# TensorE's order in a state-space scan: rows made a pair of states ahead of the sums

### Which function is being tuned?

```python
delta_A   = exp(einsum('bld,dn->bldn', delta, A))
delta_B_x = einsum('bld,bln,bld->bldn', delta, B_p, gate)
h = a * h + bx                                  # scan over l, for each b, d and n
y = einsum('lbdn,bln->bld', hs, C_p)            # sum over the 16 states n
```

### Which lines change?

For every odd n, TensorE now does `feed` (rows of states n+4 and n+5) first, and then the sums of states n-1 and n, each followed by its preparation. The same matmuls are issued with the same waits. The loops of groups 0 to 2 become one, and the last group follows the same order.

```diff
--- before.py
+++ after.py
@@ -1182,9 +1182,9 @@
                         spread_b(q, n, S_BANK + side(n))
 
                 def feed(q, n):
-                    if n % 2:
-                        fill_odd(q + (n + TURN_LAG) // N, (n + TURN_LAG) % N)
-                        spread_b(q + (n + B_LAG) // N, (n + B_LAG) % N)
+
+                    fill_odd(q + (n + TURN_LAG) // N, (n + TURN_LAG) % N)
+                    spread_b(q + (n + B_LAG) // N, (n + B_LAG) % N)
 
                 def sum_states(q, n, first):
                     k = q * N + n
@@ -1230,15 +1230,12 @@
                 fill_odd(0, 3)
                 spread_b(0, 4)
                 pe.wait_ge(gate_ready, GROUPS)
-                for n in range(N):
-                    sum_states(0, n, True)
-                    prepare(0, n)
-                    feed(0, n)
-                for q in range(1, GROUPS - 1):
-                    for n in range(N):
-                        sum_states(q, n, False)
-                        prepare(q, n)
+                for q in range(GROUPS - 1):
+                    for n in range(1, N, 2):
                         feed(q, n)
+                        for m in (n - 1, n):
+                            sum_states(q, m, q == 0)
+                            prepare(q, m)
 
                 def y_rows(q):
 
@@ -1267,25 +1264,26 @@
                                       start=True, stop=True)
                     m.then_inc(out_rows_made, 1)
 
-                for n in range(N):
-                    if n == ROWS_FROM:
-                        pe.wait_ge(yT_ready, GROUPS - 1)
-                        pe.wait_ge(router_copied, 2)
-                    if ROWS_FROM <= n < ROWS_FROM + ROWS_STEPS:
-                        for i in range(C // ROWS_STEPS):
-                            m = old_rows((n - ROWS_FROM) * (C // ROWS_STEPS) + i)
-                        m.then_inc(rows_made, 1)
-                    if n == N - 3:
-                        pe.wait_ge(bx_ready, GROUPS * len(PLAIN))
-                        pe.wait_ge(u_copied, GROUPS)
-                        y_rows(0)
-                        y_rows(1)
-                        through_out_gate(0)
-                    sum_states(GROUPS - 1, n, False)
-                    if n % 2 and n + TURN_LAG < N:
+                for n in range(1, N, 2):
+                    if n + TURN_LAG < N:
                         fill_odd(GROUPS - 1, n + TURN_LAG)
-                    if n % 2 and n + B_LAG < N:
+                    if n + B_LAG < N:
                         spread_b(GROUPS - 1, n + B_LAG)
+                    for m in (n - 1, n):
+                        if m == ROWS_FROM:
+                            pe.wait_ge(yT_ready, GROUPS - 1)
+                            pe.wait_ge(router_copied, 2)
+                        if ROWS_FROM <= m < ROWS_FROM + ROWS_STEPS:
+                            for i in range(C // ROWS_STEPS):
+                                r = old_rows((m - ROWS_FROM) * (C // ROWS_STEPS) + i)
+                            r.then_inc(rows_made, 1)
+                        if m == N - 3:
+                            pe.wait_ge(bx_ready, GROUPS * len(PLAIN))
+                            pe.wait_ge(u_copied, GROUPS)
+                            y_rows(0)
+                            y_rows(1)
+                            through_out_gate(0)
+                        sum_states(GROUPS - 1, m, False)
                 pe.wait_ge(yvar_ready, 1)
                 y_rows(2)
                 through_out_gate(1)
```

### What does the profiler show before the change?

The page is one execution under the profiler, slowest core; times in us unless marked ns, Lnnn a source line. Parts: engine busy times, 40 slices in busy tenths (PEclk is TensorE's granted clock), DMA queues, the critical chain, the costliest instruction groups (busy, mean ns, idle before and its releaser), DMA issues.

```text
span 430.6 us, 10184 instructions
## 1 busy us (share of the span) xinstructions
PE 391.0 (91%) x2668; PEld 306.7 (71%) x2669; DVE 294.9 (68%) x774; ACT 237.2 (55%) x626; POOL 276.5 (64%) x271
## 2 busy tenths in 40 slices
PE   8679999999999799999989989993799999999990
PEld 6349999999999344443533435672499999999990
DVE  4765655555556968979879979889655555555564
ACT  3635444444444459975958958139454444444430
POOL 2147777777734213896888879767477767777341
PEclk9869999999999999998999999998899999999996
DMA  7953111111233006644454545001221111112125
GB/s 255 382 194 91 51 47 43 51 49 45 45 119 93 19 0 191 202 146 145 149 146 144 162 141 153 2 2 49 68 57 46 51 43 46 46 44 43 43 101 195
DMA packets 21598, 41.97 MB, mean 97 GB/s; under 512 B 4605, under 2 KB 6148, under 8 KB 21312
## 3 DMA queue, kind: packets, MB, share of 16 engines
q1 hardware_dynamic: 16576, 32.29, 23.4%
q0 software_dynamic: 4992, 9.32, 7.9%
HBM read 34.12 MB, written 8.39 MB: 99 GB/s over the span
## 4 chain that ended last, share of the span: by engine, by line
PE 66%; DVE 10%; issue 8%; POOL 7%; DMA 4%; ACT 3%; POOLq 0%; DVEq 0%; SPq 0%; ACTq 0%
PE ps L1034 32%; PE ps L1059 15%; PE ps L1195 6%; POOL shared L617 5%; PE ps L1029 2%; PE ps L1104 2%; DMA xg<-xn_rows,get_i 1%; PE ps L1168 1%; DVE ring_space L1639 1%; DMA gate<-expert_rows 1%; PE ps L1175 1%; PE ps L958 1%; POOL xn L594 1%; PE ps L984 1%; DVE x L1556 1%
## 5 line engine op out<-in xcount | busy, mean ns | idle before, releaser
L1034 PE MATMUL ps<-xT,w_now 128*128 128x128 f32 x1248 | 152.6, 275 | 0.9 <-ACT xT L717 0.7
L1034 PEld LDWEIGHTS ps<-xT,w_now 128*128 128x128 f32 x1248 | 145.8, 192 | 1.7 <-ACT xT L717 1.1
L1515 DVE TENSOR_TENSOR hidden<-ps,hidden 128x256 f32<-128x256 f32 x156 | 59.0, 420 | 84.8 <-PE ps L1034 84.7
L565 POOL DMA_INDIRECT expert_rows<-ysb,put_i x78 | 80.3, 1030 | 48.2 <-DVE ysb L1523 25.7
L734 ACT ACTIVATE hidden<-ps 128x256 f32<-128x256 f32 x156 | 51.3, 381 | 105.7 <-PE ps L1034 105.6
L557 POOL DMA_INDIRECT xg<-xn_rows,get_i x78 | 80.6, 1033 | 41.9 <-issue 15.2
L1059 PE MATMUL ps<-w_down,hidden 128*128 x624 | 82.0, 275 | 0.0
L617 POOL TENSOR_TENSOR shared<-ring_space,w_now 128x512 f32<-128x512 f32 x48 | 60.5, 1270 | 29.4 <-DVE ring_space L1639 15.1
L1059 PEld LDWEIGHTS ps<-w_down,hidden 128*128 128x128 f32 x624 | 75.7, 192 | 0.0
L1195 PE MATMUL ps<-shared,consts 128*128 128x512 f32 x128 | 67.6, 633 | 6.1 <-POOL shared L617 6.0
L727 ACT COPY w_now<-w_gate_up 128x512 f32 x78 | 48.1, 620 | 6.4 <-issue 6.4
(11 more groups left out here) (197 smaller groups left out, 423.3 us busy)
## 6 DMA issues: line engine op xcount, KB each, us to landing
w_now<-c_rows SPq DMA_DIRECT2D x48, 256.0 KB, 3.3
w_gate_up<-in_experts SPq DMA_DIRECT2D x8, 512.0 KB, 8.9
shared<-c_rows SPq DMA_DIRECT2D x16, 256.0 KB, 3.6
xn_rows<-xn SPq DMA_DIRECT2D x8, 256.0 KB, 4.3
w_down<-in_experts SPq DMA_DIRECT2D x1, 2048.0 KB, 11.9
ring_space<-expert_rows SPq DMA_DIRECT2D x2, 1024.0 KB, 5.0
xg<-xn_rows,get_i POOLq DMA_INDIRECT x78, 2.7
expert_rows<-ysb,put_i POOLq DMA_INDIRECT x78, 2.3
```

Of the source, the lines that this page charges most:

```text
L565: pool.indirect_dma_start(out=y_dram[l], in_=ysb[:, t % RING, :], in_offset=None, out_offset=bass.IndirectOffsetOnAxis(ap=put_i[:, t:t + 1 ...
L1034: m = pe.matmul(ps[:, bank, f * P:(f + 1) * P], w_now[:, slot % W_SLOTS, first + f * P:first + (f + 1) * P], xT[:, slot % X_SLOTS, :], sta ...
L1515: dve.tensor_tensor(hact[:, slot % H_SLOTS, half], ps[:, UP_BANK[slot % 2], half], gelu[:, slot % 2, half], ALU.mult).then_inc(hact_done, 1)
```

### How long did it take before?

| | before |
|---|---|
| median of the timed runs | 432.86 us |
| the profiled execution | 432.42 us |
| its span | 430.6 us |
| TensorE matmul busy | 391.0 us (91%) |
| VectorE busy | 294.9 us (68%) |
| GpSimd busy | 276.5 us (64%) |
| ScalarE busy | 237.2 us (55%) |
| scans (L1639), 63 of them in two groups | 38.4 + 37.4 us, 1.20 us each |
| sums over states (L1195), 2 records each | 67.6 us |
| GpSimd's products (L617), 48 of them in one group | 60.5 us, 1.27 us each |

### What was expected?

The prediction took VectorE as the busiest real chain in the scans, with TensorE close behind. Three groups were to lose 0.8 us net each, the last none: 432.9 + 3 x 0.8 = 435.3 us, between 429.5 and 439.5.

### What happened to the run time?

Change in run time: +2.1%.

The changed kernel took 442.62 us, the median of 4 runs (440.1 to 446.9), against 432.52 us before (431.44 to 433.69): the ratio is 1.0214, with a 95% interval of 1.0154 to 1.0274. One execution, 446.9 us, was left out of the ratio as disturbed; the median of the three that count is 441.72 us, 9.2 us over the kernel before. So the change is slower; whether by more than 2% the interval leaves open. 435.3 us had been forecast, with 439.5 us as the upper end.

What follows compares the result with a forecast made beforehand.

Steps and rivals of the forecast that it cites:

- the 2 us wait at each start of a group goes, with 1.1 to 1.7 us net gained: At group starts: state 1's row goes ahead of the sums and transposes, ending VectorE's wait; 1.1 to 1.7 us gained per group.
- 0.7 us of waiting for sum 15: At group starts: TensorE holds back sums 12 to 15, so VectorE's addition of y waits about 0.7 us.
- B and C come about 2.7 us later and ScalarE stalls that long: Mid-group, n = 2: the matmul stands behind state 8's row, about 2.7 us later; ScalarE stalls that long before scaling state 9.
- the softplus matmul between the rows of states 9 and 11 makes state 12's row 1.8 us late: Mid-group: softplus matmul (1.10 us), companion (0.6) and two sums (1.98) precede state 11's row; state 12's comes some 1.8 us late.
- the next group starts 2.0 to 2.7 us later, net 0.3 to 1.6 us in each of three groups, 2.4 us in all: Logarithm and gate product follow late, next group 2.0 to 2.7 us later; net loss 0.3 to 1.6, say 0.8, per group.
- the last group is TensorE's own throughput, unchanged: Last group: its time is set by TensorE's own throughput, so the new order changes nothing there.
- the sum has no other term: Whole kernel: only the three groups' net losses are added, 432.9 + 3 x 0.8 = 435.3 us.

### Why was the prediction right in direction and wrong in size?

The main cause of the 9 to 10 us is the place of one matmul. TensorE multiplies the input by the B and C weights of the next group at n = 2; the changed order puts that behind the row of state 8, which cannot be made before VectorE's product of state 6 (in group 2 that row began at 237.25 us of the span, 0.05 us after the product had ended, and the matmul at 238.63). ScalarE needs the result between the decay of state 8 and the scaling of state 9, and stalled for it 3.89, 2.35 and 2.35 us. With this matmul alone put back ahead of the rows, and all else as changed, the kernel took 432.13 us (ratio 0.9996, interval 0.9961 to 1.0031), so all of the loss in the measured time went. With only the softplus matmul put ahead it still took 437.27 us (ratio 1.0112, interval 1.0064 to 1.0161). In the profiled executions 5.8 us of the 9.6 us between the changed kernel and the one with B and C ahead lie in the scans (122.30 and 116.49 us from the first scan to the last addition of y), 2.3 us ahead of them and 1.5 us behind. That 116.49 us is 1.3 us under the 117.80 us before: in the scans the rest of the new order gained a little, but no gain shows in the measured time. That the late matmul costs by way of ScalarE's stall is read from the traces; what was tested is its place. The length of the stall alone does not give the cost, since with only the softplus matmul ahead the three stalls add up to 10.1 us instead of 8.6, and the scans took 1.2 us less.

- **That the 2 us wait at each start of a group goes, with 1.1 to 1.7 us net gained.** Right. From VectorE's first product of a group to its first scan 3.64, 3.29 and 3.16 us became 1.63, 1.27 and 1.20 (first product at 197.10, scan at 198.73, and so on). The addition of y, for which 0.7 us of waiting for sum 15 had been said, waited 0.32, 0.66 and 0.33 us, which leaves 1.69, 1.36 and 1.63 us. Waits for the gate product grew to 0.48, 0.79 and 0.79 us, but they come from the late preparation in the middle of the group.
- **That B and C come about 2.7 us later and ScalarE stalls that long.** Right in mechanism, and near in size. In group 2 the matmul began 3.21 us after the start of the scan of state 4, where it had been 0.42 us, so 2.79 us later; ScalarE stalled 2.35 us there and in group 1. In group 0 it was 3.89 us, as the sums ahead of the matmul ran at the lower clock.
- **That the softplus matmul between the rows of states 9 and 11 makes state 12's row 1.8 us late.** Right in part. The wait was 1.39, 1.40 and 1.39 us, and with the softplus matmul alone put ahead it was gone, and groups 1 and 2 were 0.96 and 0.89 us shorter. But it needed the late B and C too: with those ahead and the softplus matmul left where the change puts it, the wait fell to 0.79, 0 and 0 us.
- **That the next group starts 2.0 to 2.7 us later, net 0.3 to 1.6 us in each of three groups, 2.4 us in all.** Mis-sized. The distances from first scan to first scan changed by +2.42, -0.28 and +1.26 us, 3.4 us in all. Group 0 was above the range and group 1 below it. Group 0 has the longest stall, and TensorE ran part of it at the lower clock level (0.83 of full speed from 170 to 180 us, where it had 1.00 before). Group 1 most likely came out shorter because the kernel before had such a stretch there (0.94 and 0.89 from 190 to 210 us), and the changed one had 1.00.
- **That the last group is TensorE's own throughput, unchanged.** Wrong. Its scans went 1.50 us faster, but the sums that stood behind the rows came out after the last scan: the last addition of y fell 2.60 us further behind. That is 1.1 us lost. With the last group alone in the old order 0.6 us of it came back.
- **That the sum has no other term.** This is the step that made the forecast miss its range. The stretch in which the change acts lost 4.5 us where 2.4 were forecast, and with that alone the time would have been 437 us, inside the range. 3.2 us more lie ahead of and behind it in the profiled execution, and the median of the three executions that count lies 1.6 us above that execution. None of these 4.8 us was in the sum. The spread between executions goes with the granted clock: the changed kernel took 440.1 us at a mean of 0.963, and 441.72 and 443.53 us at 0.953 and 0.952. The kernel before ran at 0.958 to 0.972. The mean clock does not explain the 2.2 us ahead of the scans, since with the B and C matmul ahead the mean was 0.963 too and they were not there.

What stays open is why the stretch ahead of the scans, whose instructions are the same, was longer too. In the three kernels whose B and C matmul is late (the change, the change with the last group in the old order, and the one with only the softplus matmul ahead) the first scan began at 165.74, 166.70 and 166.59 us; in the kernel before and the four others at 163.48 to 164.04. Half of the 2.16 us is there after the first twelve matmuls of the program, which every kernel issues alike. Before:

```profile
1.36 4.17 PE L958 MATMUL ps<-ones_b 128*128 128x512 bf16 x12 [1.36 <-POOL xnT L506]
```

With the change:

```profile
1.36 5.30 PE L958 MATMUL ps<-ones_b 128*128 128x512 bf16 x12 [1.36 <-POOL xnT L506]
```

They took 5.30 us in all three kernels with the late matmul and 4.17 to 4.92 us in the five others, so this half arises before anything that the change touches. The low stretches of the clock fell elsewhere as well (0.79 from 30 to 40 us with the change, 1.00 before; 1.00 from 10 to 20 us, 0.83 before). Behind the last addition of y the eight kernels took 147.81 to 150.26 us, the shortest of them one with the late matmul. By the Trainium skill, "TensorE: Matmul & The Clock Gate", Part 1, the chip's watch on TensorE's activity does not start with the kernel, so the stretches at the lower clock can fall differently in each execution; the spread here agrees, but three kernels on one side and five on the other may be more than chance, from one traced execution each, and what causes it is not known.

### What carries over to other kernels?

When work on an in-order engine is put ahead of other work, ask what the moved work waits for: everything behind it inherits that wait, also what was ready and what another engine needs next. Here the sums and the rows could bear it; one matmul, whose reader ScalarE does nothing else while it waits, could not. So move an order item by item, keep each producer at the place that its first consumer sets, and follow the backlog to the last stage, where it has nothing left to hide behind.

### What did the runs show of the hardware?

Idle stretches of TensorE of about 2 us were followed by the lower of its two clock levels, 1.2 instead of 2.4 GHz, in most cases here but not in all. The timeline of the changed kernel at the start of the scans, where TensorE was idle because the transposes now stand ahead of the first sums:

```profile
173.92 0.92 PE L1175 MATMUL ps<-consts,scaled 128*128 128x128 f32 x4 [2.18 <-issue]
...
175.49 2.97 PE L1195 MATMUL ps<-shared,consts 128*128 128x512 f32 x4
...
178.30 0.60 PE L1175 MATMUL ps<-consts,scaled 128*128 128x128 f32 x4
```

Two sums took 2.97 us instead of the 1.98 us that they take at the full clock, and four transposes 0.92 instead of 0.60 us; the mean granted clock from 170 to 180 us was 0.83, against 1.00 before. All six kernels that make the rows first in group 0 show 0.66 to 0.83 in that stretch; the kernel before and the one with only the rows at a group's start moved show 1.00. That last kernel shows the same thing later, at its three group starts: after 1.97 and 2.33 us of idle TensorE the six records of sums took 4.17 and 4.08 us. After 2.31 us at the third start the clock stayed at 1.00, and they took 2.74 us:

```profile
251.99 0.50 PE L1168 MATMUL ps<-bc,sel_r 64*128 64x512 f32 x1 [2.31 <-DVE ring_space L1628]
...
253.82 2.74 PE L1195 MATMUL ps<-shared,consts 128*128 128x512 f32 x6
```

The kernel before fell to the lower level too (0.70 from 198 to 200 us), and no idle stretch of TensorE between 190 and 200 us was longer than 0.51 us there; it was busy 8.24 of these 10 us. The Trainium skill, "TensorE: Matmul & The Clock Gate", Part 1, says that low activity is what takes TensorE to the lower level, and sustained work what releases it; the rows above agree in direction, but the third start shows that the length of one gap does not settle it.
